# The up products of a mixture of experts as three products of 96 rows, without moved parts, and a new order of the calls

**Profile.** The page is one execution under the profiler, slowest core; times in us unless marked ns, Lnnn a source line. Parts: engine busy times, 40 slices in busy tenths (PEclk is TensorE's granted clock), DMA queues, the critical chain, the costliest instruction groups (busy, mean ns, idle before and its releaser), DMA issues.

```text
span 105.6 us, 3165 instructions; the slowest of 8 cores (104.7 to 105.6 us)
## 1 busy us (share of the span) xinstructions
PE 95.6 (90%) x1308; PEld 78.2 (74%) x1308; DVE 55.9 (53%) x195; ACT 45.4 (43%) x94; POOL 33.1 (31%) x69
## 2 busy tenths in 40 slices
PE   0459997999999889899999999999999999999990
PEld 0246856788886677589687879998968797997980
DVE  5468666665769866765434552566814024423231
ACT  0522400643563528440249739592635062544310
POOL 6325750830097203209722920002214006400000
PEclk9999999999999999999999999999999999999999
DMA  1779969100000000000000000000000002000002
GB/s 45 113 221 145 226 151 276 38 6 0 9 0 9 0 0 6 3 6 12 0 19 0 6 0 0 0 0 6 0 0 12 12 0 78 6 0 0 0 0 74
DMA packets 2832, 3.91 MB, mean 37 GB/s; under 512 B 577, under 2 KB 2338, under 8 KB 2818
## 3 DMA queue, kind: packets, MB, share of 16 engines
q1 hardware_dynamic: 2704, 3.60, 15.0%
q10 hardware_dynamic: 114, 0.11, 0.3%
HBM read 3.19 MB, written 0.39 MB: 34 GB/s over the span
## 4 chain that ended last, share of the span: by engine, by line
PE 87%; DVE 4%; DMA 3%; ACT 1%; issue 1%; SPq 0%; DVEq 0%
PE ps L842 18%; PE ps L822 7%; PE ps L680 6%; PE ps L804 6%; PE ps L697 6%; PE ps L656 4%; PE ps L640 4%; DMA x_in<-x 3%; PE ps L741 3%; PE ps L778 3%; PE ps L813 2%; PE ps L857 2%; PE ps L619 2%; PE ps L726 2%; PE ps L583 2%; PE ps L629 2%
## 5 line engine op out<-in xcount | busy, mean ns | idle before, releaser
L1178 ACT ACTIVATE hidden<-ps,params 128x512 f32<-128x512 f32 x24 | 15.6, 684 | 15.0 <-PE ps L822 14.9
L842 PEld LDWEIGHTS ps<-down_w,hidden 128*128 128x128 f32 x168 | 21.1, 192 | 0.8 <-issue 0.2
L842 PE MATMUL ps<-down_w,hidden 128*128 128x96 f32 x168 | 21.3, 273 | 0.0
L1506 DVE SCALAR_TENSOR_TENSOR y_acc<-ps,g_mix,y_acc 128x96 f32<-128x96 f32 x20 | 5.0, 310 | 10.1 <-PE ps L842 10.1
L1119 ACT ACTIVATE probs<-ps 128x768 f32<-128x768 f32 x8 | 6.5, 808 | 8.2 <-PE ps L680 8.1
L804 PE MATMUL ps<-in_a,up_a 128*128 128x512 f32 x24 | 9.4, 447 | 0.0
L491 POOL TENSOR_TENSOR ln_rstd<-ln_var,minus_half 128x2 f32<-128x2 f32 x4 | 2.8, 703 | 19.8 <-DVE ln_var L1432 19.8
L822 PE MATMUL ps<-in_b,up_b 128*128 128x512 f32 x24 | 8.6, 439 | 0.0
L1369 DVE TENSOR_REDUCE neg_max<-ps 128x24 f32<-128x1536 f32 x4 | 7.0, 1756 | 2.1 <-PE ps L656 1.9
L486 POOL TENSOR_TENSOR ln_rstd<-ln_var,minus_half 128x2 f32<-128x2 f32 x4 | 2.8, 706 | 15.0 <-DVE ln_var L1398 15.0
L680 PE MATMUL ps<-q_sb,k_m 32*64 32x64 f32 x384 | 7.4, 221 | 0.0
(11 more groups left out here) (166 smaller groups left out, 196.4 us busy)
## 6 DMA issues: line engine op xcount, KB each, us to landing
stage_a<-w_a SPq DMA_DIRECT2D x3, 192.0 KB, 4.3
down_w<-w_down SPq DMA_DIRECT2D x1, 576.0 KB, 7.3
stage_b<-w_b SPq DMA_DIRECT2D x1, 384.0 KB, 5.5
params<-w_params SPq DMA_DIRECT2D x1, 316.0 KB, 5.1
x_in<-x SPq DMA_DIRECT2D x2, 96.0 KB, 3.1
x_in<-x SPq DMA_DIRECT2D x1, 192.0 KB, 5.4
stage_c<-w_b SPq DMA_DIRECT2D x4, 48.0 KB, 3.2
stage_a<-w_c SPq DMA_DIRECT2D x4, 48.0 KB, 4.0
```

What stands on the lines that cost most here:

```text
L842: last = pe.matmul(down_ps(g)[:, q, :], hidden[done % HIDDENS][:, q * TP:(q + 1) * TP], down_w[:, e, c * C:(c + 1) * C], start=False, stop ...
L1178: act.activation(hidden[done % HIDDENS][:, :], up_ps(n), ACT.Gelu, bias=up_bias[:, n:n + 1])\
L1506: last = dve.scalar_tensor_tensor(y_acc[t][:, q, :], down_ps(g)[:, q, :], g_mix[:, t * FP + q, e:e + 1], so_far, ALU.mult, ALU.add)
```

**Starting point.**

- median of 3 runs: 107.75 us (107.7 to 107.96)
- the profiled execution, its own time: 107.36 us
- its span on the slowest core: 105.6 us
- spans of all cores: 104.7 to 105.6 us
- granted TensorE clock of the cores: 0.994 to 1.0
- TensorE (PE) busy: 95.6 us, 90%
- VectorE (DVE) busy: 55.9 us, 53%
- ScalarE (ACT) busy: 45.4 us, 43%
- GpSimd (POOL) busy: 33.1 us, 31%
- PE's share of the chain that ended last: 87%
- PE busy from 60 to 100 us: 40.0 of 40 us

**Computes.**

```python
x = x + window_attention(group_norm(x))      # 12 heads, windows of 8 x 8, softmax
t = tokens(x)                                # 256 tokens per image, 96 channels
t = t + linear_attention(layer_norm(t))      # exp feature map, 12 heads of 8
n = layer_norm(t)
masked = top2(softmax(n @ gate_w + gate_b))  # 4 experts, two kept, shares normalised
h = gelu(einsum('bsd,edh->ebsh', n, w1) + b1)        # up: 96 -> 384 for each expert
y = einsum('ebsh,ehd->ebsd', h, w2) + b2             # down: 384 -> 96
t = t + einsum('bse,ebsd->bsd', masked, y)
```

**Patch.** The up product of a chunk becomes three products of 96 rows: two in `up_high_of` (both weight parts against the high input), one in `up_rest_of` (high weights against the rest of the input). `h2_transpose` makes one plain transpose for each pair of windows; the moved parts, the extra layouts, their loads and GpSimd's splitting of them are gone. `fold_consts` (the setup products) writes to a bank of the shifted scores and stands before the first shifted scores; it was in a tail bank. The order of calls is new on all engines; `params` is loaded after all of `x`; `busy_first` is called once with 9 and not with 1 and 5, and `busy_shifted` is not called any more.

```diff
-        wq1T_ps, lam_ps = ps[0:C, TAIL + 1, 0:C + 1], ps[0:C, TAIL + 1, C + 1:C + 2]
-        b2_ps = ps[0:C, TAIL + 1, 128:512].rearrange("p (e c) -> p e c", c=C)
+        wq1T_ps, lam_ps = ps[0:C, D_BANK + 1, 0:C + 1], ps[0:C, D_BANK + 1, C + 1:C + 2]
+        b2_ps = ps[0:C, D_BANK + 1, 128:512].rearrange("p (e c) -> p e c", c=C)
...
             load_x(0)
             load_x(1)
-            load_params()
             load_x(2)
             load_gate()
-            load_c()
-            load_a()
-            load_b()
+            load_params()
+            load_up()
             load_down()
-            move_part(0)
...
+            def round_up(e):
+                pool.wait_ge(up_loaded, 32)
+                pool.tensor_copy(up_high[:, e, :], up_w[:, e, :]).then_inc(up_rounded, 1)
+
+            def rest_up(e):
+                pool.wait_ge(up_rounded, e + 1)
+                pool.tensor_tensor(up_rest[:, e, :], up_w[:, e, :], up_high[:, e, :].bitcast(F32), ALU.subtract)\
+                    .then_inc(up_rested, 1)
...
                 pe.wait_ge(q_shifted, b + 1)
                 if g:
                     pe.wait_ge(probs_ready, g)
+                else:
+                    pe.wait_ge(wq1T_copied, 1)
+                    pe.wait_ge(b2_rest_ready, 1)
+                    pe.wait_ge(lam_col_copied, 1)
...
             def fold_consts():
-                pe.wait_ge(xh_ready, 4)
                 pe.wait_ge(params_loaded, 16)
+                pe.wait_ge(pool_const, 2)
+                pe.wait_ge(late_const, 11)
                 pe.wait_ge(lam_keep_ready, 1)
...
             def h2_transpose(b):
-
                 pe.wait_ge(h2_ready, b + 1)
                 for p in range(NP):
-                    cols = slice(p * TP, (p + 1) * TP)
-                    pe.transpose(tail_ps(b, 128, N)[:, cols], h2[b % 2][:, p, :, :, :].rearrange("n a g r -> n (a g r)"),
-                                 ident[:, :])
-                    for r in range(4):
-                        last = pe.matmul(last_ps(b)[r * G3:(r + 1) * G3, cols], h2[b % 2][:, p, 1, 0, :], ident[:, :],
-                                         start=True, stop=True)
+                    last = pe.transpose(tail_ps(b, C, N)[:, p * TP:(p + 1) * TP], h2[b % 2][:, p, :], ident[:, :])
                 last.then_inc(h2T_ready, 1)
...
-                pe.matmul(up_ps(n), up_a[:, e, c * 128:(c + 1) * 128], in_a[t][:, :], start=True, stop=False)
-
-            def up_c_of(t, quad):
-                if quad == 0:
-                    pe.wait_ge(in_c_ready, BT * (t + 1))
-                if t == 0:
-                    pe.wait_ge(c_rested, quad + 1)
-                for r in range(4):
-                    rows = slice(r * G3, (r + 1) * G3)
-                    pe.matmul(up_ps(r), up_c[rows, quad, :], in_c[t][rows, :], start=False, stop=False)
-
-            def up_b_of(t, n):
+                pe.matmul(up_ps(n), up_high[:, e, c * 128:(c + 1) * 128], in_high[t][:, :], start=True, stop=False)
+                pe.matmul(up_ps(n), up_rest[:, e, c * 128:(c + 1) * 128], in_high[t][:, :], start=False, stop=False)
+
+            def up_rest_of(t, n):
...
-                pe.matmul(up_ps(n), up_b[:, e, c * 128:(c + 1) * 128], in_b[t][:, :], start=False, stop=True)\
+                pe.matmul(up_ps(n), up_high[:, e, c * 128:(c + 1) * 128], in_rest[t][:, :], start=False, stop=True)\
                     .then_inc(up_ready, 1)
...
             gn_variance(0)
+            busy_first(9)
+            x_transpose(2)
+            k_proj(0)
+            q_proj(0)
+            v_proj(0)
             gn_variance(1)
-            busy_first(1)
-            x_transpose(2)
-            q_proj(0)
-            k_proj(0)
-            v_proj(0)
-            x_transpose(3)
             gn_shift(2)
             scores_of(0)
-            busy_first(5)
+            x_transpose(3)
+            fold_consts()
+            gn_variance(2)
             max_transpose(0)
...
-            busy_shifted(6, 9)
             gate(0)
...
             gn_mean_of(0)
+            sum_lam()
             gn_var_of(0)
-            sum_lam()
+            key_masks()
+            ones_rows_tail()
+            gn_apply(0)
             gn_mean_of(1)
-            gn_apply(0)
-            key_masks()
```

More of the change, by code:

```diff
@@ L154, in build @@
         ln2_rstd = each("ln2_rstd", NB, [128, NP])
-        h2 = each("h2_", 2, [128, NP, 2, 2, G3])
-        h2T = each("h2T", 2, [128, N])
+        h2 = each("h2_", 2, [128, NP, C])
+        h2T = each("h2T", 2, [C, N])
         scores = sb("scores", [128, NPA, NE])
@@ L164, in build @@
         g_dif, g_over = (sb(name, [128, NPA, NE, NE]) for name in ("g_dif", "g_over"))
-        in_a = each("in_a", NT, [128, FT], F32R)
-        in_b = each("in_b", NT, [128, FT], F32R)
-        in_c = each("in_c", NT, [128, FT], F32R)
+        in_high = each("in_high", NT, [C, FT], F32R)
+        in_rest = each("in_rest", NT, [C, FT], F32R)
         hidden = each("hidden", HIDDENS, [128, FT])
@@ L217, in build @@
         gate_loaded = sem("gate_loaded")
-        a_loaded = sem("a_loaded")
-        b_loaded = sem("b_loaded")
-        c_loaded = sem("c_loaded")
+        up_loaded = sem("up_loaded")
         down_loaded = sem("down_loaded")
         x_loaded = [sem(f"x_loaded{i}") for i in range(3)]
-        part_moved = [sem(f"part_moved{t}") for t in range(NT)]
         out_stored = sem("out_stored")
@@ L259, in build @@
         mask_ready = sem("mask_ready")
[L260 to L265, removed]
+        up_rounded = sem("up_rounded")
+        up_rested = sem("up_rested")
         xT_ready = sem("xT_ready")
@@ L348, in load_gate, with load_up @@
             def load_gate():
[L350 to L359, removed]
-                for r in range(4):
[L361 to L371, removed]
-                for r in range(4):
-                    sp.dma_start(stage_c[r * G3:(r + 1) * G3, :, :], last[:, :, r, :]).then_inc(c_loaded, 16)
+                for to, of, n in ((0, 0, 2 * G3), (2 * G3, 3 * G3, G3)):
+                    sp.dma_start(gate_w[to:to + n, :], w_params[of:of + n, gate_at:gate_at + NE]).then_inc(gate_loaded, 16)
+            def load_up():
+                for to, of, n in ((0, w_a[0:2 * G3, :], 2 * G3), (2 * G3, w_b[3 * G3:4 * G3, :], G3)):
+                    sp.dma_start(up_w[to:to + n, :, :].rearrange("p e h -> p (e h)"), of).then_inc(up_loaded, 16)
             def load_down():
                 sp.dma_start(down_w[:, :, :].rearrange("p e k -> p (e k)"), w_down).then_inc(down_loaded, 16)
[L378 to L383, removed]
             def store_tile(t):
@@ L527, in exp_gate_late @@
                                    g_shift[:, pairs, :], ALU.pow).then_inc(g_exp_ready[t], 1)
-            clear_gate()
+            clear_max()
             consts_first()
-            clear_max()
+            consts_late()
+            float_offsets()
             gn_rstd_of(0)
             gn_rstd_of(1)
[L534 to L538, removed]
             gn_rstd_of(2)
             gn_rstd_of(3)
[L541 to L544, removed]
+            round_up(0)
+            picks()
             ln1_rstd_of(0)
[L546 to L549, removed]
             ln1_rstd_of(1)
+            rest_up(0)
+            round_up(1)
+            round_up(2)
+            round_up(3)
             ln2_rstd_of(0)
-            rest_a(0)
+            rest_up(1)
+            rest_in(0)
             ln2_rstd_of(1)
[L554 to L559, removed]
             rest_in(1)
             ln1_rstd_of(2)
-            rest_a(3)
-            split_b(3)
+            rest_up(2)
             ln1_rstd_of(3)
+            rest_up(3)
             ln2_rstd_of(2)
@@ L576, in busy_first @@
                 for _ in range(times):
-                    pe.matmul(ps[:, D_BANK + 1, :], idle_w[:, 0:128], idle_w[:, :], start=True, stop=True)
+                    pe.matmul(ps[:, D_BANK, :], idle_w[:, 0:128], idle_w[:, :], start=True, stop=True)
             def busy_shifted(g, times):
@@ L783, in gate @@
                 pe.wait_ge(h2T_copied, b + 1)
-                pe.wait_ge(in_c_ready, b + 1)
+                pe.wait_ge(in_high_ready, b + 1)
                 if b == 0:
-                    pe.wait_ge(gate_loaded, 48)
+                    pe.wait_ge(gate_loaded, 32)
                 for p in range(NP):
@@ L790, in gate, with up_high_of @@
                 last.then_inc(gate_ready, 1)
-            def up_a_of(t, n):
+            def up_high_of(t, n):
                 e, c = n // CH, n % CH
@@ L795, in up_a_of @@
                 if n == 0:
-                    pe.wait_ge(in_a_ready, BT * (t + 1))
+                    pe.wait_ge(in_high_ready, BT * (t + 1))
                 if t == 0:
-                    pe.wait_ge(a_rested, e + 1)
+                    pe.wait_ge(up_rested, e + 1)
                 if done >= 4:
@@ L803, in up_a_of @@
                     pe.wait_ge(q_shifted, NB)
```

(340 more changed lines are left out.)

67 lines of the change are left out of this document (13 added, 54 removed).

**Estimate beforehand.** TensorE was taken to bound the kernel wherever the change acts; its terms summed to 3.3 - 3.2 - 1.0 - 1.1 = -2.0 us, with the start's two effects nearly cancelling, giving 105.6 us, range 103.6 to 107.6.

**Effect.** Change in run time: +1.5%.

The kernel got slower: 109.57 us (median of 4 executions, 109.21 to 114.17) against 107.8 us, ratio 1.0152, 95% interval 1.0111 to 1.0193. Executed again beside the later experiments it gave the same, ratio 1.0151 (1.0105 to 1.0197).

What follows compares the result with a forecast made beforehand.

Steps and rivals of the forecast that it cites:

- The start, "nearly cancelling": Kernel start: full-pace q, k and v gain up to 1.6 us; first normalised image up to 2.5 us later; taken as nearly cancelling.
- may let these run at full pace: Start: nine filling products ahead of q, k and v may let these run at full pace, gaining up to 1.6 us.
- the worst case named: Start: late params hold it by 2.5 us with nothing regained; with idle waits and dearer added products, 109 us.
- The removed filling: Filling products between y1(1) and gate(0): 2.0 us go, perhaps half of it idle time the new order must fill.
- The sum of TensorE's work: TensorE work added and removed: up products, h2 transposes, filling and setup products, 3.3 - 3.2 - 1.0 - 1.1 = -2.0 us.
- Up products: Up products: six C groups (2.6 us) go, 24 full products come at 5.3 to 7.2 us; about 3.3 us more.
- The transposes of h2: h2_transpose: eight quads at 0.36 us go, with what surrounds them about 3.2 us less.
- The filling between `y1(1)` and `gate(0)`: Between y1(1) and gate(0): 2.0 us of filling products go, perhaps half idle time to be filled; -1.0 us in the sum.
- The setup products: Setup products, 0.85 us for their largest part, move from a full stretch into the first-maxima wait; about 1.1 us less.
- The way to a slower kernel: Start and 20 to 50 us: 2.5 us late, removed filling stays idle, added products 0.30 us or more: 109 us.

**Why the prediction was wrong.**

The prediction was 105.6 us and faster, since TensorE loses more work than it gains and the later start was held to be paid back by a faster pace; measured were 109.57 us and slower.

**The main cause.** One to five of the eight cores, differing from execution to execution, are slow (105 us or more), and the slowest core sets the time; on the slow cores that were traced, TensorE stays at half its pace until 25 to 29 us. Such a core needed 107.5 us where its neighbours needed 100.1. The reason is idle time of TensorE of 0.7 to 1.9 us near 10 us, between the nine filling products and the third x transpose: the params load is issued behind all of x and the gate rows, at 3.36 us and not 1.72, it lands at 7.4 to 8.5 us, `sum_lam` waits for it on VectorE, and `key_masks` and `ones_rows_tail` also stand ahead of `gn_apply(0)`. Of the 2.2 us by which the first image came later on core 0, the wait for the load made 0.6 and these VectorE calls 1.6; no run put the calls back alone. With the params load alone put back, 30 of 32 cores kept the pace, and two of four executions took 102.5 and 103.2 us (ratio 0.9556 to the kernel before); with one slow core each the other two took 107.9 and 112.4 us. With the params left late and only TensorE's idle time filled (13 filling products for 9) the kernel took 103.5 us, ratio 0.9614. With 5 filling products it took 113.7 us, 31 of 32 cores slow. So it is the idle time, and not the lateness as such, that costs the 6 us. Why one core misses the step and another with as much idle time does not stays open.

Of TensorE's slow start the Trainium skill, TensorE: Matmul & The Clock Gate, Part 1 (The HAM clock gate), says "the default state is throttled, and activity releases the throttle", and it adds that the monitor's timing isn't started by the kernel, so that the moment of the release varies. The traces agree: all cores began at half the pace (filling products 0.43 us apart, 0.22 at full pace), and on the six cores of one execution that kept the full pace the rise came anywhere from 9 to 12 us. Idle time of 1.29 us did no harm on a core whose pace had risen at 9 us, while 1.56 us in the same execution made another core miss the step. That it is the moment that decides fits these rows, but no run set it.

**The start, "nearly cancelling".** This is the step that failed. Its two terms were right: the first normalised image came 2.2 us later on a core at full pace (9.95 against 7.79 us; up to 2.5 were given), and k, q and v took 1.86 us in place of 3.34, so 1.5 us came back; with the shorter wait behind them the first maxima were transposed at 16.41 us against 16.67. But the faster pace ("may let these run at full pace") went into the sum as if all eight cores had it, and the worst case named was to regain nothing; that the half pace could last 15 us longer had no term. It is a matter of each core's chance: over nine executions 25 of 72 cores were slow, at least one in each. The late params were priced at the 2.5 us by which they delay work; their price on such a core was half the pace for the next 15 us, 7.4 us of span (107.5 against 100.1).

**The removed filling.** The prediction read the 2.0 us of filling products between `y1(1)` and `gate(0)` as work or idle time, and asked what else could stand there, but gave the second call of `busy_first`, which goes too, no term at all. With these five products alone taken from the kernel before, it took 114.9 us in place of 107.6: with them TensorE was at full pace by 17 us on all eight cores, without them all eight were at half the pace near 20 us. Put back into the kernel after, they changed nothing (109.5 us), so there the idle time near 10 us is what costs.

**The sum of TensorE's work.** -2.0 us was predicted, and on the cores that keep the pace the span fell by 5.5 us (105.6 to 100.1):
- Up products: +3.3 predicted, +1.9 measured. On the chain they went from 15.8 us (6.1, 2.6 and 7.1 for A, C and B) to 17.7 us (6.3, 5.5 and 5.9 for the three products). The 72 products average 0.246 us, just what the 24 new ones were priced at (5.9 us). But the 24 A and 24 B products had taken 0.255 and 0.294 us, and at 0.246 each these 48 are 1.4 us cheaper, which the sum left out. In the midst of up products one takes 0.23 us.
- The transposes of h2: -3.2 predicted, from 4.6 us on the chain to 1.05, so -3.5.
- The filling between `y1(1)` and `gate(0)`: -1.0 predicted, about -2.0 in fact. `pv(2)` starts 4.6 us earlier (44.46 against 49.02 us); 0.3 us of this is there at the first maxima, about 1.3 are the setup products, 0.9 is one transpose of h2, and 2.1 are left. That the new order fills the place is argued from this remainder, not tested.
- The setup products: -1.1 predicted, about -1.3; they run within the wait for the first maxima.

Had the pace held, the forecast would have been too cautious: 103.5 us with 13 filling products against the 105.6 predicted. The way to a slower kernel was named with late params and with lost idle time, at 109 us; its number was near the measured one by luck, for its mechanism (2.5 us of delay and dearer products) was not what happened.

**What to carry to other kernels.**

Read all cores' spans before the median: two groups of spans from one program, with nothing between 102.4 and 106.1 us among 72, mean an event that a core has or hasn't, not dearer work. Where TensorE starts at half its pace, idle time in its first 12 us can cost more than it lasts (0.7 to 1.9 us cost 6 to 7 here). So a load that holds the first real products belongs ahead of loads that are needed later, and filling products should reach up to the latest core's next work. That nothing reads a filling product does not make it free to remove.

**What the runs showed of the hardware that was not expected.**

- An unbroken stretch of TensorE work did not by itself bring the full pace. On core 5 of the kernel after, PE was busy for 16 of 16 us from 12 to 28 us at the lower level throughout (k product 0.85 us at 12.14 and at 22.03 us). In the kernel before, TensorE was busy from 8 to 18 us but for 1.0 us or less, and at full pace by 17 us on all eight cores. What makes the difference stays open; with five filling products at 21 us the step came at 24 to 25 us on five cores, without them at 25 to 29 us on four, but no run separated their kind from their time.
- The granted clock reads 1.00 at the start of every core, while like products take 0.85 us and later 0.43. It showed a lower level only after a fall (0.50 from 13 us on, on a core whose q product then took 1.06 us from issue to end, where 0.59 is the full pace). A mean clock of 0.996 on a core that lost 7 us is thus no proof of full pace.
